# When GpSimd issues the first dense weights, and when the last head group's sums are totalled

**Trace summary.** The page is one execution under the profiler, slowest core; times in us unless marked ns, Lnnn a source line. Parts: engine busy times, 40 slices in busy tenths (PEclk is TensorE's granted clock), DMA queues, the critical chain, the costliest instruction groups (busy, mean ns, idle before and its releaser), DMA issues.

```text
span 3573.1 us, 48184 instructions; the slowest of 8 cores (3505.1 to 3573.1 us)
## 1 busy us (share of the span) xinstructions
PE 3480.1 (97%) x18136; PEld 1723.8 (48%) x18136; DVE 1310.6 (37%) x1430; ACT 1136.6 (32%) x1365; POOL 270.5 (8%) x392
## 2 busy tenths in 40 slices
PE   5999999999999999999998999999999999999997
PEld 3444444444444444444443444555555555544454
DVE  3232222231048888888888200360000000011225
ACT  2122212221157787778877100140000000000004
POOL 1000000000001111111112101010000000000000
PEclk8999999999999999999999999999999999999998
DMA  9832323232532232222221656586544544554447
GB/s 213 189 114 89 105 73 101 93 109 90 171 63 48 54 60 54 43 56 57 50 46 28 114 95 109 95 169 123 94 79 88 95 83 83 95 104 87 83 91 239
DMA packets 126115, 342.13 MB, mean 96 GB/s; under 512 B 44080, under 2 KB 73392, under 8 KB 102576
## 3 DMA queue, kind: packets, MB, share of 16 engines
q0 software_dynamic: 39744, 191.91, 30.1%
q1 hardware_dynamic: 86128, 146.96, 13.0%
HBM read 484.57 MB, written 46.14 MB: 149 GB/s over the span
## 4 chain that ended last, share of the span: by engine, by line
PE 91%; DMA 3%; DVE 2%; ACT 2%; issue 1%; POOL 1%; SPq 0%; DVEq 0%; ACTq 0%; POOLq 0%
PE pp L661 22%; PE pp L428 12%; PE pp L415 11%; PE pp L485 10%; PE pp L572 10%; PE pp L673 9%; PE pp L535 3%; PE pp L520 3%; PE pp L537 3%; PE pp L518 3%; PE pp L399 2%; DMA xs<-xb 2%; DVE acc L989 1%; PE pp L440 1%; DMA slabs<-wgd 1%
## 5 line engine op out<-in xcount | busy, mean ns | idle before, releaser
L661 PE MATMUL pp<-attn,slabs 128*128 128x512 bf16 (+1 forms) x4096 | 777.6, 353 | 4.8 <-DMA slabs<-wgd 4.8
L811 ACT ACTIVATE pex<-pp,bsb 128x1024 bf16<-128x1024 f32 (+1 forms) x632 | 680.4, 1085 | 168.9 <-PE pp L520 135.4
L989 DVE TENSOR_TENSOR acc<-acc,pex 128x1024 f32<-128x1024 f32 x488 | 609.3, 1249 | 85.6 <-ACT pex L811 51.6
L661 PEld LDWEIGHTS pp<-attn,slabs 128*128 128x128 bf16 x4096 | 400.7, 98 | 377.7 <-issue 6.1
L485 PE MATMUL pp<-xto,wq 128*128 128x384 bf16 (+1 forms) x2048 | 488.3, 353 | 9.4 <-ACT q L786 8.6
L428 PE MATMUL pp<-xnt,wk 128*128 128x512 bf16 x2048 | 447.9, 379 | 0.0
L415 PE MATMUL pp<-wv,xnt 128*128 128x512 bf16 x1792 | 400.5, 379 | 0.0
L572 PE MATMUL pp<-ring,attn 128*128 128x512 bf16 (+1 forms) x2016 | 391.2, 355 | 1.0 <-ACT ytm L830 1.0
L673 PE MATMUL pp<-ring,x 128*128 128x512 bf16 (+1 forms) x2016 | 387.5, 355 | 0.0
L485 PEld LDWEIGHTS pp<-xto,wq 128*128 128x128 bf16 x2048 | 197.3, 98 | 240.4 <-issue 31.6
L428 PEld LDWEIGHTS pp<-xnt,wk 128*128 128x128 bf16 x2048 | 199.1, 98 | 235.1
(11 more groups left out here) (68 smaller groups left out, 1903.7 us busy)
## 6 DMA issues: line engine op xcount, KB each, us to landing
xs<-xb SPq DMA_DIRECT2D x64, 1024.0 KB, 8.7
slabs<-wgd POOLq DMA_DIRECT2D x64, 1024.0 KB, 9.5
wq<-wqd POOLq DMA_DIRECT2D x32, 1024.0 KB, 8.2
ring<-wdd POOLq DMA_DIRECT2D x64, 512.0 KB, 6.1
ring<-w3d POOLq DMA_DIRECT2D x64, 512.0 KB, 5.8
wv<-wvd POOLq DMA_DIRECT2D x16, 512.0 KB, 30.2
wk<-wkd POOLq DMA_DIRECT2D x8, 1024.0 KB, 66.5
KDR<-kvst SPq DMA_DIRECT2D x64, 128.0 KB, 1.9
```

Of the source, the lines that this page charges most:

```text
L661: mm = t.matmul(pp[:, bank, 0:w], M.slabs[:, slab, i, :], attn[:, i, tok], start=(i == 0), stop=(i == IC - 1))
L811: s.activation(M.pex[:, n % R.npex, 0:w], src[:, 0:w], AF.Exp, bias=bsb[:, SHIFT_COL:SHIFT_COL + 1]).then_inc(s_exp, 1)
L989: v.tensor_tensor(both, both, ex.rearrange("p (a c) -> p a c", a=2), ALU.add).then_inc(s_add, 1)
```

**Starting point.**

| | before |
|---|---|
| median of 3 runs | 3574.12 us |
| the profiled execution | 3574.69 us |
| its span, on core 3 | 3573.1 us |
| spans of cores 0, 1, 2, 3 | 3551.7, 3507.0, 3535.9, 3573.1 us |
| spans of cores 4, 5, 6, 7 | 3549.4, 3505.1, 3539.4, 3569.3 us |
| granted TensorE clock on core 3, mean | 0.992 |
| TensorE busy | 3480.1 us, 97% |
| VectorE, ScalarE, GpSimd busy | 1310.6, 1136.6, 270.5 us |
| add of a full step on VectorE (L989), mean | 1.249 us |
| exponential of a step on ScalarE (L811), mean | 1.085 us |
| L546 on TensorE waited for the split L1132 | 11.8 us in 5 waits, the longest 4.9 us |
| L661 on TensorE waited for the slab load | 4.8 us in 1 wait |

**Task.**

```python
qkv = q @ w_qkv.T
...
probs = jax.nn.softmax(scores, axis=-1)
attn = jnp.einsum('bkgst,btkd->bskgd', probs, vh)
attn = attn.reshape(Bq, Sq, NHEADS * HEAD_D)
return attn @ w_dense.T
...
x = x + _layernorm(_L0_attn_ref(_layernorm(x, axis=-1), L0_attn_w_qkv, L0_attn_w_dense), axis=-1)
x = x + _layernorm(_L0_ffn_ref(_layernorm(x, axis=-1), ...), axis=-1)
```

**Patch.** In the last head group, the total of a unit comes five steps behind its last step instead of four. GpSimd no longer issues its first 12 to 16 dense loads at once as soon as the last query is due, but ahead of each split only as many as twice the number of steps between the later of two points (the last query's step, three steps behind the end of the unit before) and two steps ahead of this unit's end. What isn't issued by the last unit is issued after it. On cores 3 and 7, fourteen loads stood ahead of the split of unit 52; now none does, and twelve stand ahead of that of unit 53.

```diff
@@ -80,7 +80,7 @@
         self.steps = self.tile0[NP]
         self.tstep = []
         for u in range(self.NU):
-            at = self.last(u) + 4
+            at = self.last(u) + (5 if u >= self.NU - NP else 4)
             self.tstep.append(max(at, self.tstep[-1] + 3) if self.tstep else at)
         self.early = [u + 2 < self.NU and self.tstep[u] + 2 > self.tile0[u + 2] for u in range(self.NU)]
         self.cstep = {}
@@ -1144,9 +1144,11 @@
             while w_next < 4 * KVH and R.qdone[R.TQ * (w_next // 4 - 1) + R.TQ - 4 + w_next % 4] < R.last(u):
                 load_wq(w_next // 4, w_next % 4)
                 w_next += 1
-            while n_next < NR and R.qdone[R.NQ - 1] < R.last(u) and (R.big or n_next < 14):
+            room = 2 * (R.last(u) - 2 - max(R.qdone[R.NQ - 1], R.last(u - 1) + 3 if u else 0))
+            while n_next < NR and room > 0 and (R.big or n_next < 14):
                 load_dense(n_next)
                 n_next += 1
+                room -= 1
             split(u)
```

**Estimate beforehand.** The prediction took TensorE to bound the kernel, busy for 97% of the span, with VectorE pacing once the stall is gone. 5.2 + 1.5 = 6.7 us plus about 0.3 us gave 3567.2 us, 8 times in 10 between 3563.8 and 3571.0 us.

**After the run.** Run time stayed within half a per cent, down by 0.22%.

| | before | after |
|---|---|---|
| median of 20 runs | 3575.39 us | 3567.47 us |
| the profiled execution | 3574.69 us | 3565.50 us |
| its span, on core 3 | 3573.1 us | 3563.9 us |
| spans of cores 0, 1, 2, 3 | 3551.7, 3507.0, 3535.9, 3573.1 us | 3547.8, 3505.1, 3532.5, 3563.9 us |
| spans of cores 4, 5, 6, 7 | 3549.4, 3505.1, 3539.4, 3569.3 us | 3543.4, 3502.9, 3531.0, 3561.4 us |

The ratio of the times is 0.9978, with a 95% interval of 0.9970 to 0.9985: 0.22% or 7.9 us faster. (The single runs scatter by some 7 us, and this leaves out those in which the cores of one die were disturbed.)

A forecast was written before the change was run, and what follows sets the result against it.

The forecast's parts named there:

- a TensorE wait is worth only what VectorE gets back: Last head group: the 4.93 us stall isn't all kept; VectorE's 1.25 us a step against TensorE's 1.05 us sets the pace.
- what unit 52 was to give, 5.2 us: Unit 52: VectorE regains 4.21 us of waiting for the reciprocal and about 1 us of small gaps.
- the share of the earlier units, put at 0.3 us: Before unit 52: about 0.3 us gained from earlier waits.
- the end of the stage, 1.5 us: After the last totals: last exponential ahead of the inversion removes a 1.33 us wait and leaves one step fewer; 1.5 us.
- the wait at unit 52: TensorE's 4.93 us wait for GpSimd's split goes nearly whole, with split 52 done near 1957.9 and one more step of slack.
- the loads come in time: Start of the dense phase: weights are needed from 1973, and twelve loads issued by 1964.4 are in time.
- The stated way to a slower kernel: TensorE stands 3 to 4 us for split 53, clock drops, dense phase starts late: 3582 us; slower by over 0.2%: 0.03.

The follow-up runs named there:

- loads 7 and 5: Whole change, but seven loads ahead of split 52 and five ahead of split 53, not none and twelve; stage 109.73 and 109.72 us, no ratio of times.

**Why the prediction was right in its time and partly wrong in its terms.**

**The outcome and its cause.** The kernel became 7.9 us faster (ratio 0.9978, 0.9970 to 0.9985). The cause is that VectorE, which adds the exponentials, no longer stands idle in the last head group, where it sets the pace. On core 3 the stage from the total of unit 48 to that of unit 55 became 7.7 us shorter (117.45 to 109.71 us), and 7.2 us on core 7. Up to the total of unit 53 it is 6.5 us (105.26 to 98.79 us), and there VectorE's recorded waits were 6.4 us before and none after; the other 1.3 us come behind that total, from the order at the end. Two things had made VectorE idle. At each unit TensorE stopped for GpSimd's split, because the total stood only four steps behind, and that held back the next exponentials. And once, at unit 52, fourteen loads (7.44 us of GpSimd) stood ahead of the split, and the reciprocal came 4.2 us late for VectorE.

**The time was met more closely than the sum.** The forecast summed 7.0 us (5.2 at unit 52, 0.3 before it, 1.5 at the end) and took them from 3574.12 us, the median of 3 runs, to 3567.2 us. Over 20 runs the medians were 3575.39 and 3567.47 us: the gain was 0.9 us larger than the sum and the start 1.3 us higher, and that the two met within 0.3 us is luck. Whether the gain would pass 0.2% was left open (chances of 0.47 and 0.50); it was 0.22%, between 0.15 and 0.30%. In the trace of core 3 the three terms measured 4.3, 2.2 and 1.3 us.

**Right: a TensorE wait is worth only what VectorE gets back.** The prediction said that the 4.93 us stall would not be kept as it stands, since VectorE sets the pace. With a sixth step TensorE got one more step of room, and the stage stayed at 109.71 us on core 3 (110.20 us on core 7, where the clock fell once), although waits of 1.3 to 1.8 us remained at units 50 to 53. With four of VectorE's adds cut short, which spared it 3.3 us, the stage fell to 107.18 us on core 3 and 108.50 us on core 7.

**Too large: what unit 52 was to give, 5.2 us.** The forecast took the wait of 4.21 us for the reciprocal and 1 us of small gaps, with no load ahead of the split and one more step. Between the adds that join the halves of units 52 and 53 VectorE took 19.21 us before and 14.94 us after, 4.3 us less. With the rule for the loads put in alone the whole stage became only 3.1 us shorter on core 3 and 2.0 us on core 7: the wait for the reciprocal went from 4.2 to 0.4 us on core 3, but the waits for exponentials stayed at 2.0 us. These belong mostly to the four-step distance: with five steps and the loads as before they were 1.0 us.

**Wrong: the share of the earlier units, put at 0.3 us.** It measured 2.2 us. I had looked at one gap of 0.31 us of VectorE just ahead of unit 52 and not at units 49 to 51, where the same waits return at each unit. With five steps for units 53 to 55 alone, beside the loads' rule, the stage took 112.93 us and 113.46 us; giving units 49 to 52 the fifth step too made it 109.71 and 109.70 us, 3.2 to 3.8 us less, of which a part falls at unit 52 itself. Five steps alone, with the fourteen loads left in front of the split, saved 5.9 and 6.2 us. So the fifth step is worth more than the loads' rule whichever comes first (5.9 against 3.1 us alone, 4.6 against 1.9 us on top of the other, on core 3), but not by the small gaps only: alone it also brings the wait for the reciprocal from 4.2 to 0.5 us. That one term was too large and another too small, so that their sum was nearly right, is luck as well.

**Right: the end of the stage, 1.5 us.** With the total of unit 53 a step later, the last exponential goes ahead of the inversion. The 1.33 us wait of the last weighing is gone, the first dense matmul comes 1.08 us behind that total and not 3.12 us, and 0.61 us of it is lost again in a wait at the total of unit 54, as foreseen. The whole change gained 1.3 us behind the total of unit 53, and five steps for units 53 to 55 alone, beside the loads' rule, measured 1.4 us on both cores.

**Partly right: the wait at unit 52.** It was to vanish nearly whole; 1.62 us of the 4.93 us stayed. The split took 1.60 + 1.94 us, not 1.31 + 1.94 us, and TensorE, gaining in the earlier units, came further ahead of VectorE than I had reckoned. It costs nothing: with a sixth step the waits changed and the stage of core 3 did not.

**Right: the loads come in time.** The first dense matmul came at 1967.7 us, and no matmul of the dense projection (L572) waited for its weights, neither before nor after; the stretch from the total of unit 54 to that of unit 55, dense matmuls between the two, took 5.62 us before and 5.61 us after. The stated way to a slower kernel (a stand of 3 to 4 us at unit 53, the lower clock behind it, and a late dense phase) did not come: TensorE stood 1.67 us, and the clock stayed up. Its 3582 us had not been summed from rows.

**The clock was a part of it, not the cause.** Behind the 4.93 us, matmuls started 0.43 us apart up to 1966.2 us, then 0.215 us; the granted clock was 0.50 from 1959.8 to 1966.4 us and 1.00 from 1967 us. The Trainium skill, "TensorE: Matmul & The Clock Gate", "Wait — 56ns, not 53.3ns?", gives 426.7 ns and 215.7 ns between the starts of 512-column matmuls at the two levels; the trace agrees. With the loads' rule alone there was no such fall behind unit 52 on core 3, and the stage became only 3.1 us shorter. But the forecast had not counted the falls behind the shorter waits: between the totals of units 49 and 51 the traces with four steps took 43.51 us where the clock stayed up (core 7 before the change) and 43.96 to 44.34 us where it fell once (five traces), and with five steps 42.37 us. So in that stretch 1.1 us of the gain is the waits' and 0.5 to 0.8 us the clock's. How the 3.1 us at unit 52 are shared between the two was not parted. A hint of size: with five steps alone both cores stood 3.36 us there, matmuls then started 0.43 us apart for 5.9 us on core 3 and for 3.4 us on core 7, and the way to the total of unit 53 took 14.07 and 13.22 us, 0.85 us more with the longer fall.

**What to carry to other kernels.**

When TensorE waits for another engine's result, ask which engine has no idle time over the whole stretch. Sum that engine's idle time over every repetition of the pattern, not at the one conspicuous stall: here the largest wait (4.93 us), removed alone, gave 3.1 us on one core and 2.0 us on the other, while one more step of distance at every unit, alone, gave 5.9 and 6.2 us. Two remedies for the same wait do not add up either: together they gave 7.7 us. An engine that both computes and issues transfers should issue no more ahead of a due result than ends before its inputs are ready (here seven loads, 3.75 us, were free, and fourteen were not); and once the pacing engine runs without a gap, more lead for the waiting engine buys nothing, as the sixth step showed.

**What the runs showed of the hardware that was not expected.**

TensorE's clock fell behind waits far shorter than the 4.93 us, and not behind each of them. In this stage matmuls went to the 0.43 us distance behind waits of 3.36, 2.73, 2.70, 2.69, 2.54, 2.06, 1.98 and once 1.48 us, but stayed at 0.215 us behind others of 2.72, 2.70 and 2.69 us. Of the seven traces of cores 3 and 7 in which no wait for a split was over 1.8 us (both cores with the whole change, with loads 7 and 5, and with six steps, and core 3 with four adds cut short), six show no fall and one shows one, which cost 0.5 us. A fall lasted 2.5 to 6 us.

GpSimd and VectorE slow each other. The cast of 512 columns took 0.61 us at unit 53 and 1.60 us at unit 52 after the change, where VectorE's add L980 began 0.1 us before it. The next four VectorE adds, of which the first two overlap that split, took 6.19 us, against 5.20 us for four adds a little later without a split. The Trainium skill, "GPSIMD Engine Reference", "1. Specifications", says that GpSimd's SBUF interfaces are shared with VectorE, with contention against VectorE instructions that have two SBUF inputs. The trace agrees: these adds read two tiles, and two of them together with the split lengthened their row by 1.0 us. As VectorE sets the pace here, each such split would cost the stage about 6.19 - 5.20 = 1.0 us by this. That is an estimate from these rows; whether it can be gained back was not tried.
